# Cross-attention scores on four row tiles into four banks, and a transformer's shift product and norm chain one step later

## The chip, the cores and the metric

The kernel runs on one core of a Trainium2 chip. The metric is the device time of one execution in microseconds (us); lower is better.

## The reference

The input `x` has 2 batches of 1024 rows of 256 columns, the context 2 batches of 154 rows. Four blocks follow each other, each added to `x` through a tanh gate:

```python
x = x + tanh(g_xattn[0]) * L0_xattn(layernorm(x), ctx, ctx)   # 16 heads of 16, softmax over 154 keys
x = x + tanh(g_ffn[0])   * L0_ffn(layernorm(x))               # 64 routed experts, 8 per row, and a shared one
x = x + tanh(g_xattn[1]) * L1_xattn(layernorm(x), ctx, ctx)   # the same heads; rows not selected give zero
x = x + tanh(g_ffn[1])   * L1_ffn(layernorm(x))               # two transformer layers, below
```

A cross attention is, for every head, `softmax(q k^T / 4) v`, then the output projection `Wo`. The last block has two layers, each with a local attention (8 heads of 64, a window of 128 rows and the one before it) and a gated feed-forward part. What the change touches there is `shift_token` ahead of each part, which moves the second half of the columns down by one row, and the normalisation that follows it in the second part:

```python
x = x + attention(shift_token(x) @ wqkv) @ wo
h = shift_token(x)
h = (h - h.mean(-1)) / sqrt(h.var(-1) + 1e-05) * lg + lb
a, g = split(h @ w1 + b1)
x = x + (a * gelu(g)) @ w2 + b2
```

## The kernel before

The kernel is one program with four stages: the first cross attention, the experts, the second cross attention, the transformer. The 2048 rows are 16 tiles of 128 rows. Products that need the precision of fp32 are split into a rounded high part and a low remainder and done as three products (`split_product`, whose three calls are recorded as lines 104, 105 and 106: high by high, low by high, high by low).

**`attend()` (L585)** is a software pipeline with one step per tile. A step works on three tiles: the scores of tile n, the softmax weights, value products and context of tile n-1, the normalisation and output of tile n-2. In each step the engines have written-out orders:

- TensorE: four score products into the four banks of `psS`, one bank for four heads with 128 keys each (heads 0 to 3 in bank 0 and so on; `kmain` holds each head's keys in its own 16 rows with zeros in the others, so each bank's product contracts 128 rows and runs over 512 columns, three times for the split). Each is announced by the semaphore `s_s`, and bank g waits for its own subtraction of the tile before (`s_sub`). Then the transposes of `cu`, the unnormalised context of tile n-2 (L702), once ScalarE has evacuated it; the product with the other 26 keys (rest) into a fifth bank; then, for tile n-1, transposes of the exponentials (`psT`, L730), value products into four column tiles of 32 columns (L756), the transposed context and the output product, in an order in which each evacuation has other work beside it.
- VectorE: the maxima of the four banks (L867), `normalise()` (the reciprocal of the sums and `cx`, L844), the maximum of the rest, then four subtractions (L880) with `output()` of tile n-2 after the third, then the subtraction of the rest. `output()` (L851) waits for TensorE's output product and updates `x`.
- ScalarE: the evacuation of the context to `cu` (L796), evacuations of the transposed weights to `pT` (L807) and of the context to `cxT`, in the first attention the rounding of a chunk of the transformer's weights (`high`), then the exponentials of the new tile in two halves (L820) and of the rest.
- GpSimd: the split of the queries, `xb` (x and the bias), in the first attention the low part of the weight chunk.

**`transformer()`** (stages L1804) runs 32 tiles (two layers of 16) through seven roles, each some steps behind the one before: h (input), a (projection, rotary, scores), p, q (attention output), r (norm and up projection), f and g (gated down projection of two tiles at once). f has work on odd steps, g on even ones. Lines in question:

- TensorE's step (L2078): `project()` makes the three thirds of the projection (k, q, v; 512 columns each, L104 to L106) into `psA`, then transposed weights of q, the transposed normed tile `hn` of r (L2109), up and down products (L2118 for the down product), heads, values (L2073), scores on 64-row tiles (L2178), the transposed input, the attention's output product, and last the shift product (L2185), which waits for `xm` and reads it.
- VectorE's step (L2358): the first rotation (L2363, L2367), `hn` (L2414), the second rotation, norms, evacuations and low parts, masked maxima (L2391) in two halves, between them `yo` (L2481) and `xm` (L2485, the sum of x and the attention's output), then in the second layer the update of x (L2492), the copies into `hs` (L2496, L2497), the two norm statistics (L2499, L2502) and the reciprocal `invert` (L2405).
- GpSimd's step (L2006): weights times the reciprocals, `rl` (the inverse deviation, L2023), the two sums of the rotations (L2029), then the norms.
- ScalarE's step (L2239): evacuations and the exponentials (L2255).

SP issues the loads; the second layer's `wqkv` and the rotary table are loaded in the middle of the transformer.

Of the kernel before, what the change touches and what calls it, by code (L numbers as in the profile page):

```python
# [26 lines left out]
P = 128  # L27
# [157 lines left out]
def project(nc, keep, A, pre, layer, qT, kmain, krest, vmain, vrest, woT, gbo, kept):  # L185
# [5 lines left out]
    with ExitStack() as ctx:  # L191
# [269 lines left out]
        def _(dve):  # L461
# [36 lines left out]
            if select:  # L498
# [12 lines left out]
                for m in range(KC):  # L511
                    heads = slice(m * HC, (m + 1) * HC)
                    for b in range(B):
                        dve.tensor_scalar(ksel[:, m, b, heads], hmask[:], kbar[:, m, b:b + 1], 1.0 / KEYS,
                                          ALU.mult, ALU.mult)
                    ins = dve.tensor_copy(qsel[:, m, heads], hmask[:])
# [68 lines left out]
def attend(nc, keep, pre, layer, qT, kmain, krest, vmain, vrest, woT, gbo, kept, A, split, early):  # L585
# [3 lines left out]
    with ExitStack() as ctx:  # L589
# [70 lines left out]
        def _(pool):  # L660
            pool.memset(pr[:].rearrange("p b h w -> p (b h w)"), 0.0).then_inc(s_z, 1)

            def step(i, b):
                n = B * i + b
                i1, a, n1, have1 = lagged(i, b, 1)
                if not isinstance(i, int) or i < TB:
                    queries = qT[:, :, bass.ts(i + b * TB, P)]
                    wait(pool, s_s, 5 * n - 5)
# [18 lines left out]
        def _(pe):  # L687
            def step(i, b):
# [3 lines left out]
                if not isinstance(i, int) or i < TB:  # L692
                    pe.wait_ge(s_q1, 2 * n + 2)
                    for g in range(NG):
                        m, h0 = g * HB // HC, g * HB % HC
                        wait(pe, s_sub, 5 * n - 4 + g)
                        keys = [part[:, b, m, h0:h0 + HB, :].rearrange("p h k -> p (h k)") for part in kmain]
                        split_product(pe, psS[:, g, :], [((q1[:, b, m, :], q1l[:, b, m, :]), keys)]).then_inc(s_s, 1)
# [5 lines left out]
                if not isinstance(i, int) or i < TB:  # L704
                    wait(pe, s_sub, 5 * n)
                    for m in range(KC):
                        keys = [part[:, b, m].rearrange("p h w -> p (h w)") for part in krest]
                        mm = split_product(pe, psS[:, NG, m * HC * RW:(m + 1) * HC * RW],
# [118 lines left out]
        def _(dve):  # L827
# [3 lines left out]
            def step(i, b):  # L831
# [32 lines left out]
                if live:  # L864
                    for g in range(NG):
                        dve.wait_ge(s_s, 5 * n + g + 1)
# [4 lines left out]
                    dve.wait_ge(s_s, 5 * n + NG + 1)  # L871
# [6 lines left out]
                    for g in range(NG):  # L878
# [4 lines left out]
                        if have2 and g == 2:  # L883
                            output()
                    dve.tensor_tensor(pr[:, b, :, 0:KREST], rests, mx[:, b, :, None].to_broadcast([P, H, KREST]),
                                      ALU.subtract).then_inc(s_sub, 1)
                if have2 and not live:
                    normalise()
                    output()
# [933 lines left out]
def transformer(nc, keep, A, split, early):  # L1823
# [3 lines left out]
    with ExitStack() as ctx:  # L1827
# [137 lines left out]
        def _(pool):  # L1965
# [40 lines left out]
            def step(h, a, p, q, r, f, g):  # L2006
# [13 lines left out]

                if r.live:
# [4 lines left out]
                if a.live:  # L2026
                    for j, done in ((0, s_k1), (1, s_qr)):
                        pool.wait_ge(s_t, 2 * a.n + j + 1)
                        pool.tensor_tensor(ta[:, j, :], ta[:, j, :], tb[:, j, :], ALU.add).then_inc(done, 1)  # L2029
# [34 lines left out]
        def _(pe):  # L2064
# [13 lines left out]
            def step(h, a, p, q, r, f, g):  # L2078
                def project():
                    pe.wait_ge(s_he, a.n + 1)  # L2080
                    wait(pe, s_qke, 2 * a.n)
                    for j, third in enumerate((1, 0, 2)):
# [100 lines left out]
                def shift():  # L2183
                    pe.wait_ge(s_xm, q.n + 1)
                    mm = pe.matmul(psA[:, 2, 0:P], tf.shift[:], xm[:, q.s, P:D], start=True, stop=q.first)  # L2185
                    if not q.first:
                        mm = pe.matmul(psA[:, 2, 0:P], tf.last[:], xm[:, (q.s - 2) % UN, P:D], start=False, stop=True)
                    mm.then_inc(s_sh, 1)

                if a.live:  # L2190
                    project()
                if q.live:
                    transpose_weights()
                if r.live:
# [28 lines left out]
                if q.live:  # L2223
                    output()
                    shift()
# [110 lines left out]
        def _(dve):  # L2336
# [21 lines left out]
            def step(h, a, p, q, r, f, g):  # L2358
# [52 lines left out]
                if r.live:  # L2411
                    dve.wait_ge(s_rl, 2 * r.n + 2)
                    wait(dve, s_nt, r.n)
                    dve.tensor_scalar(hn[:], hs[:], mv[:, 0:1], rl[:], ALU.subtract, ALU.mult).then_inc(s_hn, 1)  # L2414
                if a.live:
                    dve.wait_ge(s_qkv, 3 * a.n + 2)
                    rotate(1)
# [29 lines left out]
                if g.live:  # L2447
# [3 lines left out]
                                      tf.b2[:, g.layer, None, :].to_broadcast([P, B, D]), ALU.add).then_inc(s_yf, 1)  # L2451
                if a.live:
# [26 lines left out]
                if g.live:  # L2479
                    dve.wait_ge(s_yf, g.w + 1)  # L2480
# [117 lines left out]
```

## Time and profile before

| | us |
|---|---|
| median of 3 runs | 1995.71 |
| lowest and highest | 1994.01, 1999.34 |
| profiled execution | 1994.69 |
| its span in the trace | 1992.9 |
| TensorE matmul, busy | 1650.1 (83%) |
| TensorE weight load, busy | 1260.0 (63%) |
| VectorE, busy | 1187.7 (60%) |
| GpSimd, busy | 905.3 (45%) |
| ScalarE, busy | 882.6 (44%) |

The mean granted clock of TensorE is 0.934 of full speed. The busy time says how long an engine had an instruction running; weight loads overlap matmuls. The shares are means over the four stages, so each stage has to be read by itself. In the trace, PE is TensorE's matmul, PEld its weight load, DVE VectorE, ACT ScalarE and POOL GpSimd. The first cross attention's tiles run from about 75 to 237 us of the span, the experts to about 1035, the second attention to about 1206, the transformer from about 1215 to the end.

### The profile page before, as it was taken

The numbers are of one execution on the slowest core, as the hardware profiler recorded it, in microseconds if no ns is written. First come the engines' busy times: TensorE is split into PE (matmuls) and PEld (weight loads), VectorE is DVE, ScalarE is ACT, GpSimd is POOL, SyncE is SP. The second block draws the span as 40 slices with busy tenths as digits, with TensorE's granted clock in tenths as the row PEclk, the third lists the DMA queues.
The fourth block names the chain that finished last, engine by engine and source line by source line (L and its number), as shares of the span: only waits on it lengthen the run. The fifth ranks groups of instructions, "written<-read, shape, count | busy, mean of one in ns | idle before, by whom it ended". The sixth has DMA issues, their size and how long they took to land. (4 is left out here: it accounts for less than half of the span.)

```text
span 1992.9 us, 34501 instructions
## 1 busy us (share of the span) xinstructions
PE 1650.1 (83%) x10796; PEld 1260.0 (63%) x10797; DVE 1187.7 (60%) x3305; ACT 882.6 (44%) x2065; POOL 905.3 (45%) x918
## 2 busy tenths in 40 slices
PE   3899876799999999904429995799999989999985
PEld 2577633577777777602117773588888778888874
DVE  6577569433333333378677774777667766777652
ACT  1466531233333333301105552566666656666651
POOL 4233242477777777504011114555554545545530
PEclk8999988899999999957759998899999999999998
DMA  2233222166665547381020003000000220000001
GB/s 75 97 115 124 89 98 65 54 198 201 220 210 179 179 145 251 121 337 33 0 80 10 1 2 98 1 2 1 1 1 2 86 78 15 1 1 2 1 1 43
DMA packets 84958, 160.40 MB, mean 80 GB/s; under 512 B 19372, under 2 KB 61408, under 8 KB 81760
## 3 DMA queue, kind: packets, MB, share of 16 engines
q1 hardware_dynamic: 66016, 103.69, 15.7%
q0 software_dynamic: 18816, 55.07, 8.4%
q8 instruction: 73, 1.20, 0.2%
q14 instruction: 53, 0.43, 0.1%
HBM read 115.81 MB, written 42.81 MB: 80 GB/s over the span
## 5 line engine op out<-in xcount | busy, mean ns | idle before, releaser
L1583 PE MATMUL ex_psG<-dp_wgu,ex_xT 128*128 x672 | 244.2, 486 | 0.2
L1626 DVE TENSOR_TENSOR ex_hd<-ex_sg,ex_psG 128x176 f32<-128x176 f32 x168 | 56.8, 338 | 279.0 <-ACT ex_sg L1613 279.0
L1556 POOL DMA_INDIRECT moe_outs<-ex_yo,ex_idxs x168 | 165.9, 988 | 87.8 <-issue 53.5
L1550 POOL DMA_INDIRECT ex_xg<-moe_rows,ex_idxb x168 | 163.2, 971 | 52.1 <-issue 44.5
L1589 PE MATMUL ex_psD<-dp_wd,ex_hT 128*128 x672 | 172.6, 379 | 0.6 <-ACT ex_hT L1608 0.6
L2255 ACT ACTIVATE tf_pm<-tf_pm,tl_nb,tl_rqk 128x256 f32<-128x256 f32 x256 | 151.3, 596 | 15.5 <-DVE tl_nb L2398 15.2
L1589 PEld LDWEIGHTS ex_psD<-dp_wd,ex_hT 128*128 128x128 f32 x672 | 127.7, 190 | 44.7 <-issue 0.8
L1583 PEld LDWEIGHTS ex_psG<-dp_wgu,ex_xT 128*128 128x128 f32 x672 | 114.4, 190 | 63.9 <-issue 14.5
L807 ACT ACTIVATE ad_pT<-ad_psT 128x512 f32<-128x512 f32 x160 | 92.0, 596 | 118.4 <-PE ad_psT L730 118.4
L2023 POOL TENSOR_TENSOR tl_rl<-tl_mv,tf_eps 128x1 f32<-128x1 f32 x32 | 6.5, 204 | 284.1 <-DVE tl_mv L2502 284.1
L677 POOL TENSOR_TENSOR ad_xb<-keep_x_sb,at_gbo 128x256 f32<-128x256 f32 x32 | 23.2, 726 | 230.4 <-DVE keep_x_sb L851 230.4
L1603 ACT ACTIVATE ex_xT<-ex_psX 128x256 f32<-128x256 f32 x168 | 64.4, 383 | 137.0 <-PE ex_psX L1570 133.5
L1613 ACT ACTIVATE ex_sg<-ex_psG 128x176 f32<-128x176 f32 x168 | 53.3, 317 | 160.5 <-PE ex_psG L1583 160.5
L2017 POOL TENSOR_TENSOR tf_pm<-tf_pm,tl_ri 128x1024 f32<-128x1024 f32 x64 | 119.9, 1893 | 3.9 <-DVE tl_ri L2405 3.9
L104 PE MATMUL tl_psS<-tl_hnT,tf_w_hi 128*128 128x256 f32 (+1 forms) x384 | 112.5, 293 | 5.1 <-DVE tl_hnTl L2433 5.1
L106 PE MATMUL tl_psS<-tl_hnT,tf_w_lo 128*128 128x256 f32 (+1 forms) x384 | 109.8, 286 | 0.0
L105 PE MATMUL tl_psS<-tl_hnTl,tf_w_hi 128*128 128x256 f32 (+1 forms) x384 | 109.4, 285 | 0.0
L2034 POOL TENSOR_TENSOR tl_rqk<-tl_sc,keep_minus_half 128x8 f32<-128x8 f32 x64 | 105.4, 1648 | 6.4 <-DVE tl_sc L2425 5.4
L867 DVE TENSOR_REDUCE ad_mx<-ad_psS 128x4 f32<-128x512 f32 x128 | 87.5, 691 | 33.0 <-PE ad_psS L106 30.1
L2029 POOL TENSOR_TENSOR tl_ta<-tl_ta,tl_tb 128x512 f32<-128x512 f32 x64 | 84.6, 1324 | 46.1 <-DVE tl_tb L2367 46.1
L2118 PE MATMUL tl_psE<-tf_w,tf_hid 128*128 128x256 f32 (+1 forms) x384 | 95.0, 392 | 1.1 <-DVE tf_hid L2381 1.1
L2391 DVE CUSTOM_DVE_ANT_0 tf_pm<-tl_psS,tf_mask 128x256 f32<-128x256 f32 x256 | 92.8, 419 | 4.0 <-PE tl_psS L2178 4.0
(365 smaller groups left out, 4591.2 us busy)
## 6 DMA issues: line engine op xcount, KB each, us to landing
dp_wgu<-L_ffn_guT SPq DMA_DIRECT2D x64, 352.0 KB
co_a<-moe_outs SPq DMA_DIRECT2D x16, 1024.0 KB
dp_wd<-L_ffn_dT SPq DMA_DIRECT2D x64, 176.0 KB
ad_raw<-tf_split SPq DMA_DIRECT2D x16, 426.5 KB
tfw_hi<-ad_high SPq DMA_DIRECT2D x16, 426.5 KB, 2.5
tfw_lo<-ad_low SPq DMA_DIRECT2D x16, 426.5 KB, 2.9
ea_wqkv_hi<-tfw_hi SPq DMA_DIRECT2D x2, 1536.0 KB, 6.1
ea_wqkv_lo<-tfw_lo SPq DMA_DIRECT2D x2, 1536.0 KB, 9.3
```

The source lines that it names most:

```text
L104: pe.matmul(out, ah, bh, start=(first and n == 0), stop=False)
L105: pe.matmul(out, ah, bl, start=False, stop=False)
L106: mm = pe.matmul(out, al, bh, start=False, stop=(last and n == len(parts) - 1))
L1550: pool.indirect_dma_start(out=xg[:, t.s, :], out_offset=None, in_=dp.rows, in_offset=bass.IndirectOffsetOnAxis(ap=idxb[:, t.s:t.s + 1], ax ...
L1556: pool.indirect_dma_start(out=dp.outs, out_offset=bass.IndirectOffsetOnAxis(ap=idxs[:, u.s:u.s + 1], axis=0), in_=yo[:, u.s, :], in_offset ...
L1583: mm = pe.matmul(psG[:, a.par, 0:2 * EI], xT[:, a.par, k, :], wgu[:, bass.ds(expert_a % RING, 1), k, :], start=(k == 0), stop=(k == KC - 1))
L1589: mm = pe.matmul(psD[:, d.par, 0:D], hT[:, d.par, k, :], wd[:, bass.ds(expert_d % RING, 1), k, :], start=(k == 0), stop=(k == 1))
L2017: pool.tensor_tensor(pm[:, p.s % 2, heads, :], pm[:, p.s % 2, heads, :], ri[:, p.s % 2, heads, None].to_broadcast([P, IC, 2 * P]), ALU.mul ...
L2034: pool.tensor_tensor(rqk[:, a.s % 2, heads], sc[:, heads], keep.power[:, 0:HEADS], ALU.pow).then_inc(s_rq, 1)
L2118: mm = pe.matmul(psE[:, t * D:(t + 1) * D], hid[0:n, k, t * P:(t + 1) * P], tf.w2[0:n, k, :], start=(k == 0), stop=(k == FC - 1))
L2255: ins = act.activation(pm[:, t.s % 2, s, :], pm[:, t.s % 2, s, :], ACT.Exp, bias=nb[:, s:s + 1], scale=rqk[:, t.s % 2, HEADS + s:HEADS + s ...
L2391: ins = dve.tensor_tensor_reduce(pm[:, a.s % 2, s, :], scores_of(s), mask, 1.0, 3 * MASKED, ALU.add, ALU.max, mx[:, s:s + 1])
```

## The change

In the cross attentions each of the four banks of scores gets the products of one group of 32 rows (four of them, q's rows 32 g to 32 g + 31), as a 32-row by 128-column tile of TensorE: for each half m of the 256 query columns and each part of the split, four products of 256 columns (two heads of 128 keys), one in each row group, each into its own bank. That makes 24 products of 256 columns in place of 12 of 512. The heads stand in another order in the banks for it; the host permutes `Wv`, `bv` and `Wo` to match, and the two head masks in `project()` follow. All 24 are announced by one increment of `s_s`, so the first maximum waits for the last product, and TensorE waits for all four subtractions of the tile before ahead of its first product. `output()` stands behind the last subtraction.

In the transformer the shift product leaves the end of the step of role q and runs in the following step, between the k and q thirds and the v third of the projection. The copies and statistics on VectorE go with it, between the two rotations of that step, and `hn` behind the second rotation. `yo` moves up behind `yf`, and GpSimd's first sum ahead of `rl`.

```diff
@@ attend(), GpSimd and TensorE
-                    wait(pool, s_s, 5 * n - 5)
+                    wait(pool, s_s, 2 * n - 2)
...
                     pe.wait_ge(s_q1, 2 * n + 2)
-                    for g in range(NG):
-                        m, h0 = g * HB // HC, g * HB % HC
-                        wait(pe, s_sub, 5 * n - 4 + g)
-                        keys = [part[:, b, m, h0:h0 + HB, :].rearrange("p h k -> p (h k)") for part in kmain]
-                        split_product(pe, psS[:, g, :], [((q1[:, b, m, :], q1l[:, b, m, :]), keys)]).then_inc(s_s, 1)
+                    wait(pe, s_sub, 5 * n - 1)
+                    for m in range(KC):
+                        for part, (q, keys) in enumerate(((q1, kmain[0]), (q1, kmain[1]), (q1l, kmain[0]))):
+                            for g in range(NG):
+                                rows, heads = slice(RW * g, RW * (g + 1)), slice(2 * g, 2 * g + 2)
+                                mm = pe.matmul(psS[:, g, m * 2 * KMAIN:(m + 1) * 2 * KMAIN], q[rows, b, m, :],
+                                               keys[rows, b, m, heads, :].rearrange("p h k -> p (h k)"),
+                                               start=(part == 0), stop=(part == 2))
+                    mm.then_inc(s_s, 1)
...
-                        mm = split_product(pe, psS[:, NG, m * HC * RW:(m + 1) * HC * RW],
+                        mm = split_product(pe, psS[:, NG, :].rearrange("p (g m x) -> p m g x", m=KC, x=2 * RW)[:, m],
                                            [((q1[:, b, m, :], q1l[:, b, m, :]), keys)])
@@ attend(), VectorE
+                    dve.wait_ge(s_s, 2 * n + 1)
                     for g in range(NG):
-                        dve.wait_ge(s_s, 5 * n + g + 1)
...
-                        if have2 and g == 2:
-                            output()
                     dve.tensor_tensor(pr[:, b, :, 0:KREST], rests, mx[:, b, :, None].to_broadcast([P, H, KREST]),
                                       ALU.subtract).then_inc(s_sub, 1)
+                    if have2:
+                        output()
@@ transformer(), GpSimd
+                if a.live:
+                    add(0, s_k1)
                 if r.live:
                     pool.wait_ge(s_mv, r.n + 1)
...
                 if a.live:
-                    for j, done in ((0, s_k1), (1, s_qr)):
-                        pool.wait_ge(s_t, 2 * a.n + j + 1)
-                        pool.tensor_tensor(ta[:, j, :], ta[:, j, :], tb[:, j, :], ALU.add).then_inc(done, 1)
+                    add(1, s_qr)
@@ transformer(), TensorE
-                    for j, third in enumerate((1, 0, 2)):
+                    for j, third in ((0, 1), (1, 0)) if part == 0 else ((2, 2),):
...
                 if a.live:
-                    project()
+                    project(0)
+                if r.live:
+                    shift()
                 if q.live:
                     transpose_weights()
+                if a.live:
+                    project(1)
                 if r.live:
                     transpose_normed()
...
                 if q.live:
                     output()
-                    shift()
@@ transformer(), VectorE
                     rotate(0)
                 if r.live:
+                    dve.wait_ge(s_sh, r.n + 1)
+                    wait(dve, s_hn, r.n)
+                    dve.tensor_copy(hs[:, 0:P], xm[:, r.s, 0:P])
+                    dve.tensor_copy(hs[:, P:D], psA[:, 2, 0:P]).then_inc(s_hs, 1)
+                    dve.wait_ge(s_hs, r.n + 1)
+                    dve.bn_stats(st[:], hs[:]).then_inc(s_st, 1)
+                    dve.wait_ge(s_st, r.n + 1)
+                    dve.nop(nofuse=True)
+                    dve.bn_aggr(mv[:], st[:]).then_inc(s_mv, 1)
+                if a.live:
+                    dve.wait_ge(s_qkv, 3 * a.n + 2)
+                    rotate(1)
+                if r.live:
                     dve.wait_ge(s_rl, 2 * r.n + 2)
                     wait(dve, s_nt, r.n)
                     dve.tensor_scalar(hn[:], hs[:], mv[:, 0:1], rl[:], ALU.subtract, ALU.mult).then_inc(s_hn, 1)
-                if a.live:
-                    dve.wait_ge(s_qkv, 3 * a.n + 2)
-                    rotate(1)
...
                                       tf.b2[:, g.layer, None, :].to_broadcast([P, B, D]), ALU.add).then_inc(s_yf, 1)
+                    dve.wait_ge(s_yf, g.w + 1)
+                    dve.tensor_tensor(both, yf[:], xm[:, g.s:g.s + 2, :], ALU.add).then_inc(s_yo, 1)
...
-                if g.live:
-                    dve.wait_ge(s_yf, g.w + 1)
-                    dve.tensor_tensor(both, yf[:], xm[:, g.s:g.s + 2, :], ALU.add).then_inc(s_yo, 1)
...
-                if q.live:
-                    dve.wait_ge(s_sh, q.n + 1)
-                    wait(dve, s_hn, q.n)
-                    dve.tensor_copy(hs[:, 0:P], xm[:, q.s, 0:P])
-                    dve.tensor_copy(hs[:, P:D], psA[:, 2, 0:P]).then_inc(s_hs, 1)
-                    dve.wait_ge(s_hs, q.n + 1)
-                    dve.bn_stats(st[:], hs[:]).then_inc(s_st, 1)
-                    dve.wait_ge(s_st, q.n + 1)
-                    dve.nop(nofuse=True)
-                    dve.bn_aggr(mv[:], st[:]).then_inc(s_mv, 1)
@@ the host's layout()
+    places = np.arange(D).reshape(KC, NG, 2 * DH).swapaxes(0, 1).reshape(-1)
     for layer in range(2):
+        a[f"L{layer}_xattn_Wv"] = a[f"L{layer}_xattn_Wv"][places]
+        a[f"L{layer}_xattn_bv"] = a[f"L{layer}_xattn_bv"][places]
+        a[f"L{layer}_xattn_Wo"] = a[f"L{layer}_xattn_Wo"][:, places]
```

## Rows read from the trace of the kernel before

**Rows 1.** Busy time by stretch: us, PE (count) PEld DVE ACT POOL, clock, DMA, GB/s.

```profile
82.00:237.00 155.00, 145.37 (x1239) 112.17 (x1238) 111.01 (x223) 99.39 (x159) 54.28 (x55) 1.00 0.34 120
...
1290.00:1990.00 700.00, 636.06 (x5060) 550.91 (x5057) 465.16 (x1431) 418.45 (x1044) 344.91 (x294) 0.98 0.05 16
```

**Rows 2.** Timeline of a first-attention step: start, us, instruction, [idle before it, releaser].

```profile
115.16 0.48 PE L104 MATMUL ad_psS<-at_kmain,ad_q 128*128 128x512 f32 x1
...
115.57 1.06 ACT L820 ACTIVATE ad_pm<-ad_pm 128x1024 f32<-128x1024 f32 x1 [0.17 <-DVE ad_pm L880]
...
116.14 2.75 DVE L867 TENSOR_REDUCE ad_mx<-ad_psS 128x4 f32<-128x512 f32 x4
...
116.98 0.57 ACT L796 ACTIVATE ad_cu<-ad_psO 128x512 f32<-128x512 f32 x1
...
117.77 0.59 PEld L702 LDWEIGHTS ad_psO<-keep_ident,ad_cu 128*128 128x128 f32 x4
...
119.09 0.42 DVE L844 TENSOR_TENSOR ad_cx<-ad_psO,ad_rc 128x256 f32<-128x256 f32 x1
...
120.53 0.42 PE L756 MATMUL ad_psO<-ad_pT,at_vmain 128*32 128x128 f32 x8 [0.34 <-ACT ad_pT L807]
...
126.03 0.48 PE L104 MATMUL ad_psS<-at_kmain,ad_q 128*128 128x512 f32 x1
```

**Rows 3.** Timeline of a second-attention step, same columns.

```profile
1127.94 0.48 PE L104 MATMUL ad_psS<-at_kmain,ad_q 128*128 128x512 f32 x1
...
1128.35 1.06 ACT L820 ACTIVATE ad_pm<-ad_pm 128x1024 f32<-128x1024 f32 x1 [0.97 <-DVE ad_pm L880]
...
1132.08 0.42 DVE L844 TENSOR_TENSOR ad_cx<-ad_psO,ad_rc 128x256 f32<-128x256 f32 x1
...
1133.31 0.43 PE L756 MATMUL ad_psO<-ad_pT,at_vmain 128*32 128x128 f32 x8 [0.34 <-ACT ad_pT L807]
```

**Rows 4.** Timeline of TensorE: the transformer's last value products, then scores on 64-row tiles.

```profile
1364.94 0.28 PE L2073 MATMUL tl_psE<-tf_pTs,tl_v 128*64 128x128 f32 x2
1365.36 0.39 PE L2178 MATMUL tl_psS<-tl_kTs,tl_qTs 64*128 64x256 f32 x2
1365.55 0.31 PE L2178 MATMUL tl_psS<-tl_kTl,tl_qTs 64*128 64x256 f32 x2
1365.67 0.31 PE L2178 MATMUL tl_psS<-tl_kTs,tl_qTl 64*128 64x256 f32 x2
```

**Rows 5.** TensorE's waits, 1215 to 1995 us: waiter, releaser, total us, times, longest.

```profile
PE tl_psA L2185 <- DVE tl_xm L2485: 22.6, 32, 1.0
```

**Rows 6.** Timeline around the end of an odd transformer step.

```profile
1414.94 0.19 ACT L2255 ACTIVATION_READ_ACCUMULATOR tf_pm<-tf_pm,tl_nb,tl_rqk 128x1 f32 x1
...
1415.38 0.69 DVE L2363 TENSOR_TENSOR tl_ta<-tl_psA,ea_rots 128x512 f32<-128x512 f32 x1
...
1419.13 0.25 PEld L2109 LDWEIGHTS tl_psA<-keep_ident,tl_hn 128*128 128x128 f32 x2
```

**Rows 7.** Timeline around the end of an even transformer step.

```profile
1389.27 0.30 PEld L2185 LDWEIGHTS tl_psA<-tl_xm,tf_shift 128*128 128x128 f32 x2 [1.18 <-DVE tl_xm L2485]
...
1389.74 0.48 PE L104 MATMUL tl_psA<-ea_wqkv_hi,tl_hT 128*128 128x512 f32 x1
...
1390.11 0.19 ACT L2255 ACTIVATION_READ_ACCUMULATOR tf_pm<-tf_pm,tl_nb,tl_rqk 128x1 f32 x1
...
1390.71 0.23 DVE L2496 COPY tl_hs<-tl_xm 128x128 f32<-128x128 f32 x1
...
1391.90 0.69 DVE L2363 TENSOR_TENSOR tl_ta<-tl_psA,ea_rots 128x512 f32<-128x512 f32 x1
...
1393.17 0.40 DVE L2414 TENSOR_SCALAR tl_hn<-tl_hs,tl_mv,tl_rl 128x256 f32<-128x256 f32 x1
...
1395.65 0.25 PEld L2109 LDWEIGHTS tl_psA<-keep_ident,tl_hn 128*128 128x128 f32 x2
```

**Rows 8.** Timeline of VectorE in the second layer.

```profile
1703.40 0.75 DVE L2492 SCALAR_TENSOR_TENSOR keep_x_sb<-tf_y,keep_gates,keep_x_sb 128x512 f32<-128x512 f32 x1
```

## What I predict, and from what

> **What bounds the kernel now.** I read the busy time by stretch first, then single steps of the three stretches that the change touches as timelines, then the totals of who waited for whom. TensorE is the engine to follow in all of them: it works 145.37 of 155 us in the first attention and 636.06 of 700 us in the transformer, at a granted clock of 1.00 and 0.98 (2.4 GHz nearly throughout), while VectorE has 111.01 and 465.16 us [rows 1]. So its stalls and what ends them set the time. But a busy engine says nothing of *which* wait will end last when its own work shrinks; for that I walk each step.
>
> A step of the first attention takes 10.87 us (115.16 to 126.03) [rows 2]. In it the score products run to about 117.7 us; the transposes of `cu` are loaded at 117.77, right behind them, though ScalarE had `cu` ready at 117.55 (116.98 + 0.57). ScalarE's exponentials before that stood 0.17 us for VectorE's subtraction, which stands behind `output()` of the tile before. VectorE's maxima start at 116.14, after the first of four banks, and `cx` is done at 119.51 (119.09 + 0.42). The value products (L756) begin at 120.53, 5.37 us into the step, released by the evacuation of the transposed weights; from there 5.50 us go to the next step in a chain of transposes and evacuations that the change leaves alone. The second attention has the same step (5.37 us from 1127.94 to 1133.31), only that the exponentials stand 0.97 us for the subtraction and `cx` is done at 1132.50 [rows 3].
>
> In the transformer, TensorE's largest single wait is that of the shift product for `xm`: 22.6 us in 32 times [rows 5].
>
> **Row tiles.** Removed: 12 products of 512 columns per tile, some 2.7 us of TensorE. Added: 24 of 256 columns, six rounds of four tiles. The trace has no 32-row tiles; the nearest row is the transformer's scores on two 64-row tiles, where a pair of 256 columns starts every 0.12 us (1365.55 to 1365.67) [rows 4]. Bounds of a round of four: 0.12 us if all four overlap, 0.24 us if only pairs do; not below, since 256 columns in one tile need that 0.12. The four column tiles of 32 columns at L756 take 0.42 us for eight products of 128 columns (120.53) [rows 2], about the 0.39 that the first pair of 256 columns takes (1365.36), so fours do overlap here; I take 0.13. The weights of a tile are 128 columns there and 32 here, which is why 0.24 stays in the range. A change of tile shape costs too: the first pair of the transformer's scores starts 0.42 us after the last value product (1364.94 to 1365.36) where 0.12 is usual, so 0.30 us more at the entry [rows 4]; the exit falls into the wait for `cu`.
>
> The Trainium skill, TensorEngine Tiling (Array Packing), Key Properties, says that changing the tiling mode drains the engine; the trace agrees, by these 0.30 us. The Trainium skill, TensorE: Matmul & The Clock Gate, "Measured speedup vs the span model", gives 3.07 times for four row tiles; that would be 2.73 / 3.07 = 0.89 us, a round of 0.15 in place of 0.13, and a sum about 3 us smaller; no run here shows it yet.
>
> Now what ends last. One semaphore stands for all four banks, so the maxima wait for the whole product. Start of the scores to start of the maxima: 0.08 (the slow first round) + 5 x 0.13 + 0.10 (to the last product of the sixth) + 0.35 (its 0.28 to 0.31 us and the release) = 1.18 us, where 0.98 stands now. From there to `cx` done takes 119.51 - 116.14 = 3.37 us in the first attention and, with one product more, 3.58 in the second; the value products need `cx`. That gives 1.18 + 3.37 + 0.10 = 4.65, with the drain 4.95 against 5.37: **0.42 us** per step. The other chain, over `cu`: with `output()` behind the subtractions the exponentials wait no more, 0.26 us (0.17 and the lost overlap), and 0.18 us is the time that `cu` lies ready now: 0.45 us, just behind. In the second attention `cu` comes 1.2 us earlier, but `cx` sets the step: 4.86 + 0.30 = 5.16, **0.21 us**. So a product shortened by 1.9 us pays 0.2 to 0.4, as the maxima no longer run beside it. The stretch has 14 such steps per attention (tiles 2 to 15): 14 x 0.63 = 8.8 us. The last tile of each attention, where TensorE only waits for the exponentials, gains their wait once, 0.17 + 0.97 = 1.1 us. Ends: at 0.12 and no drain 14 x (0.45 + 0.57) = 14.3 us gained; at 0.24, 14 x (0.24 + 0.45) = 9.7 us lost.
>
> The wait for all four subtractions costs nothing in steady state (they end 8 us into a step of 10.4); in the second tile it eats what the first tile gains. Behind TensorE's wait nothing else stands on its queue that could run. Moving `output()` last on VectorE makes GpSimd's `xb` and `low` no later than now, since `output()` waits for its product either way. The queries' buffers are freed by the same event. The rest product keeps its six products and writes runs of 64 columns in place of 256 in a row: nothing at best, six times 0.12 = 0.7 us at worst; no row has a strided output, I take 0. The host's permutation and the two head masks in `project()` cost nothing that the timeline could show: a few columns each.
>
> **The transformer.** The shift (0.47 us, 1389.27 to 1389.74) stays on TensorE; removed is its wait. TensorE could start the next projection 1.18 us earlier and the shift's 0.47 later in the step [rows 7]. But the norm chain that VectorE ran beside that projection (hs copies, statistics: 1390.71 to 1391.90, less the reciprocal's 0.1: 1.09 us) moves between the two rotations, and `hn` behind the second. From the first rotation to `hn`: 1.27 (1391.90 to 1393.17) now; 1.27 + 1.09 + 1.27 = 3.63 after. GpSimd's first sum now goes ahead of `rl`; it ends as the second rotation does, so `hn` is VectorE's matter.
>
> *Even to odd step* (the projection at 1389.74). The first rotation follows `invert`, which needs the fourth exponential, 1390.30 (1390.11 + 0.19); so it starts at 1390.44 in place of 1391.90, `hn` is done at 1390.44 + 3.63 + 0.40 = 1394.47, and TensorE by its own work (1388.12 + 5.91 + 0.47) gets to the transposes of `hn` at 1394.5, against 1395.65 [rows 7]. The gated up product follows through ScalarE and VectorE with the same delay: 1.05 us gained. This needs `yo` out of the way of `xm`; it goes into VectorE's idle time while it waits for ScalarE's `qTs`, so it is free, and about 0.1 us if that idle time shrinks. In the second layer the final update of x (0.75 us) still stands ahead of `invert` [rows 8]: 1.05 - 0.66 = 0.39.
>
> *Odd to even step*. ScalarE reloads a table before its exponentials there; the fourth ends at 1415.13. The first rotation can move only from 1415.38 to 1415.27; today the norm chain fills just that wait. `hn` is then done at 1415.27 + 3.63 + 0.40 = 1419.30, TensorE takes it at 1419.4 instead of 1419.13 [rows 6]: 0.3 us **lost**. The wait for `xm` becomes a wait for `hn`.
>
> Fourteen boundaries are odd to even with a projection, 13 even to odd, of those eight with a first-layer down product and five with a second-layer one. At two of the eight (steps 17 and 19) the rotary table or the reloaded weights end last; the later third of the projection also issues the load of the second layer's wqkv later, which the rotary table waits behind on SP's queue. I count nothing for these two. Sum: 6 x 1.05 + 5 x 0.39 - 14 x 0.3 = 4 us gained. Bounds: the whole wait, 22.6 us, gained; some 9 us lost (below).
>
> **Sum.** 8.8 + 1.1 + 4 = 13.9 us. The profiled execution took 1994.69 us (span 1992.9), 1 us under the median of the three, 1995.71. 1994.69 - 13.9 = 1981 us.
>
> **Rivals.** *Only pairs of row tiles overlap* (the slower end): the place is the score product, the price 0.69 us per pair of steps of the two attentions; it decides from a round of 0.17 (second attention) or 0.20 us (first). For it: 128 weight columns per tile, never shown for fours. Against: L756. Time: 1994.7 + 9.7 - 1.1 - 4 = 1999 us, and more if even pairs suffer. *VectorE doesn't start the first rotation earlier*: then `hn` is 0.3 to 0.4 us late at all 25 boundaries, 9 us: 1994.7 - 9.9 + 9 = 1994 us. For it: the odd boundary, where this is so. *The whole wait for xm is recovered* because `hn` keeps up: 1994.7 - 9.9 - 22.6 = 1962 us; against it the order on VectorE. *The strided rest product costs 0.7 us*: the first attention's `cu` chain then loses 0.25 per step, the second has cover: 1990 us.
>
> **How the numbers follow.** Forecast 0.55, pairs only 0.13, rotation not earlier 0.12, wait recovered 0.08, strided output 0.08, the rest 0.04 elsewhere. The forecast's own range is 1974 to 1988; the range to hold 8 in 10 goes from the recovered wait, 1962, to just beyond pairs only, 2000. About 0.3% (6 us) is what a measurement of this kernel can tell from no change. Faster by more: 0.50 of the forecast, 0.08 and some of the rest, 0.60. Slower by more: pairs only at its worse end, with the late rotation on top, 0.10. Same: 0.30.
>
> **What would show it.** Right: rounds of four 32-row products about 0.13 us apart; maxima starting 1.2 us into the step; value products released by `cx`; steps of about 10.45 and 10.66 us; no wait of the shift product for `xm`, but one of TensorE for `hn` at each odd to even boundary; even to odd 1 us shorter in the first layer. Wrong: rounds of 0.2 or more; value products still released by the evacuation; waits for `hn` at every boundary or at none; a lower granted clock in the attentions.

## The result and the profile after

The changed kernel took 1977.68 us (median, 1976.12 to 1978.51) against 1995.7: a ratio of 0.9906, interval 0.9889 to 0.9924. Forecast were 1981 us and a range of 1962 to 2000. The profiled execution took 1977.68 us with a span of 1976.0, where the span was 1992.9. Cut at the same instructions of both traces (the evacuation of the first and the last `cu` of each attention), those 16.9 us divide so:

| stretch | before, us | after, us | difference |
|---|---|---|---|
| to the first `cu` of attention 1 | 84.58 | 84.04 | -0.5 |
| attention 1, first to last `cu` | 160.28 | 151.91 | -8.4 |
| to the first `cu` of attention 2 | 808.26 | 811.97 | +3.7 |
| attention 2, first to last `cu` | 161.03 | 148.87 | -12.2 |
| from there to the end | 778.75 | 779.21 | +0.5 |

So between these marks the attentions gave 20.5 us where 9.9 were forecast, the transformer gave nothing where 4 were, and 3.7 went where nothing was; 1.6 of these 3.7 belong to the start of the second attention, and 2.0 lie ahead of the experts' first product, in code that the change leaves alone (both below). The busy time by stretch (us, PE, PEld, DVE, ACT, POOL, clock, DMA share, GB/s) answers to [rows 1]:

```profile
82.00:237.00 155.00, 129.51 (x1476) 97.49 (x1475) 109.00 (x228) 101.15 (x165) 53.72 (x55) 1.00 0.35 123
...
1290.00:1990.00 700.00, 623.26 (x4947) 536.68 (x4944) 467.76 (x1392) 405.12 (x1012) 340.90 (x286) 0.98 0.05 17
```

TensorE lost 16 us of work in the first attention's 155 us, though that stretch now holds some 15 steps in place of 14. A step of the second attention, which answers to [rows 3] (timeline, from 1117.39 to 1127.47):

```profile
1117.39 0.39 PE L699 MATMUL ad_psS<-at_kmain,ad_q 32*128 32x256 f32 x4
1117.61 0.29 PE L699 MATMUL ad_psS<-at_kmainl,ad_q 32*128 32x256 f32 x4
1117.73 0.29 PE L699 MATMUL ad_psS<-at_kmain,ad_q1l 32*128 32x256 f32 x4
...
1118.09 0.28 PE L699 MATMUL ad_psS<-at_kmain,ad_q1l 32*128 32x256 f32 x4
...
1118.42 2.48 DVE L871 TENSOR_REDUCE ad_mx<-ad_psS 128x4 f32<-128x512 f32 x4 [1.43 <-PE ad_psS L699]
1118.58 0.65 PE L706 MATMUL ad_psO<-keep_ident,ad_cu 128*128 128x128 f32 x4 [0.21 <-ACT ad_cu L800]
...
1121.32 0.42 DVE L848 TENSOR_TENSOR ad_cx<-ad_psO,ad_rc 128x256 f32<-128x256 f32 x1
...
1121.79 0.42 PE L760 MATMUL ad_psO<-ad_pT,at_vmain 128*32 128x128 f32 x8 [0.96 <-DVE ad_cx L848]
...
1126.38 1.16 PE L780 MATMUL ad_psO<-ad_pT,at_vrest 128*128 128x128 f32 x8
...
1127.47 0.39 PE L699 MATMUL ad_psS<-at_kmain,ad_q 32*128 32x256 f32 x4
```

The four row tiles overlap: rounds start 0.12 us apart (0.22 for the first), and from the first product's start to the last one's end it takes 0.98 us (1117.39 to 1118.37) where it took 3.00 (115.16 to 118.16 in the step of [rows 2]), 3.06 times less. The Trainium skill, TensorE: Matmul & The Clock Gate, "Measured speedup vs the span model", gives 3.07 times for four row tiles at 512 columns; the trace agrees with it at 256. The product of the rest, with its strided output, takes 0.96 us for its six products as before. The value products are released by `cx`, as forecast. The step takes 10.08 us; its fellows agree to 0.02. In the first attention a step takes 10.26 us, and there TensorE waits for ScalarE's `cu`, before the value products for an evacuation:

```profile
113.46 0.39 PE L699 MATMUL ad_psS<-at_kmain,ad_q 32*128 32x256 f32 x4
...
115.45 0.66 PE L706 MATMUL ad_psO<-keep_ident,ad_cu 128*128 128x128 f32 x4 [1.01 <-ACT ad_cu L800]
...
118.04 0.42 PE L760 MATMUL ad_psO<-ad_pT,at_vmain 128*32 128x128 f32 x8 [0.34 <-ACT ad_pT L811]
```

In the transformer the wait for `xm` is gone but for three times; others stand in its place. TensorE's waits (line, releaser: us, times, longest; from 1198 us), which answer to [rows 5]:

```profile
PE tl_psA L2118 <- DVE tl_hn L2439: 16.4, 24, 2.9
PE tl_psE L2081 <- DVE tf_pTs L2387: 9.5, 14, 0.7
PE tl_psS L2187 <- DVE tl_kTl L2482: 8.9, 16, 1.4
...
PE tl_psA L104 <- DMA tf_wo_lo<-tfw_lo: 5.6, 1, 5.6
...
PE tl_psA L2194 <- DVE tl_xm L2506: 1.5, 3, 0.5
```

### The profile page after: what moved, and what is told of

Same layout as the page of the kernel before. It is cut to its first block and busy times, and to the rows that moved or that the text cites. A ratio compares the mean times of both kernels' runs of the same rounds, so it can differ in the third digit from the quotient of the medians.

```text
span 1976.0 us, 35269 instructions
## 1 busy us (share of the span) xinstructions
PE 1607.5 (81%) x11180; PEld 1219.4 (62%) x11181; DVE 1194.9 (60%) x3305; ACT 878.1 (44%) x2065; POOL 911.5 (46%) x918
## 5 line engine op out<-in xcount | busy, mean ns | idle before, releaser
L2021 POOL TENSOR_TENSOR tf_pm<-tf_pm,tl_ri 128x1024 f32<-128x1024 f32 x64 | 126.1, 1990 | 3.9 <-DVE tl_ri L2417 3.9
L871 DVE TENSOR_REDUCE ad_mx<-ad_psS 128x4 f32<-128x512 f32 x128 | 79.5, 683 | 69.9 <-PE ad_psS L699 69.9
L104 PE MATMUL tl_psA<-ea_wqkv_hi,tl_hT 128*128 128x512 f32 x192 | 84.7, 441 | 16.5 <-POOL tl_xm L2008 6.5
```

The source lines that it names most:

```text
L104: pe.matmul(out, ah, bh, start=(first and n == 0), stop=False)
L2021: pool.tensor_tensor(pm[:, p.s % 2, heads, :], pm[:, p.s % 2, heads, :], ri[:, p.s % 2, heads, None].to_broadcast([P, IC, 2 * P]), ALU.mul ...
```

## The experiments

Times of steps are those between two starts of TensorE's projection (transformer) or two evacuations of `cu` (attentions). A long step is one with an up product (23.47 us before in the first layer, 23.63 in the second), a short one has the down product (19.92).

**The attentions' part alone.** The transformer is that of before.

> The attentions' part of the change, with the transformer as before. If the whole gain comes from the attentions and the transformer's part gives and takes alike: some 17 us less than before, 1978 us, steps of 10.26 and 10.08 us in the two attentions. If the transformer's part gains 4 us, as the prediction had it: 1982 us or more.

1976.56 us, ratio 0.9911 (0.9894 to 0.9927), span 1974.1; steps of 10.26 and 10.08 us. The whole gain is the attentions'.

**The transformer's part alone.**

> The transformer's part alone, with the attentions as before. If it gives back at the change of layers and in the last steps what it gains in between (4.0 us gained over the first layer's steps, 2.4 lost at the second layer's start, 1.6 gained, 2.7 lost at the end): 1994 us, within 1.5 us of before. If it gains 4 us net: 1991 us.

1994.31 us, ratio 0.9991 (0.9982 to 1.0001). The long steps of the first layer are 0.66 us shorter (22.81), the short ones 0.11 longer (20.03); in the second layer 0.28 and 0.11. The step at the change of layers is 2.26 us longer, and from the last projection to the end it takes 95.55 us where 92.62 stood. It gives back what it gains.

**`output()` last, in the old attentions.**

```diff
-                        if have2 and g == 2:
-                            output()
...
+                    if have2:
+                        output()
```

> Before, with output() behind the last subtraction in both attentions and nothing else. If TensorE's score products end last (they run 0.2 us longer than cu takes), the exponentials stop waiting and the steps stay 10.87 us: no change. If the exponentials' wait of 0.17 and 0.97 us is on the path: steps of 10.6 and 9.9 us, some 17 us less.

Steps of 10.87 us as before, span 1994.7. With whole-array scores the exponentials' wait lay off the path.

**Row tiles, but `output()` between the subtractions.**

> The attentions' part alone, but output() again between the third and the fourth subtraction. If the exponentials' wait for the subtraction decides once the row tiles have made the scores short (cu then ends last in the first attention): steps of some 10.5 us in the first attention and some 10.5 in the second, 10 us more than the attentions' part alone, 1986 us. If the chain over the maxima and cx sets both steps, as the prediction had it for the second: steps of 10.26 and 10.08 us, no change.

Steps of 10.53 us in both attentions, 1989.53 us. The exponentials wait again, and TensorE waits for `cu` 0.9 us a step in the second attention too. So the two edits are worth something only together: the tiles alone give 0.34 us a step, `output()` alone nothing, both 0.61 and 0.79.

**The second attention's start.** After the change it takes 23.1 us from the copy of the mask of kept rows (`at_kept`) to the first `cu`, 21.5 before. The second tile's products wait for all four subtractions of the first, and the granted clock is down when they come. Timeline and busy time by stretch, after the change, the timeline first:

```profile
1036.31 0.59 PE L699 MATMUL ad_psS<-at_kmain,ad_q 32*128 32x256 f32 x4 [4.78 <-DVE ad_pm L884]
```

and the busy time, with the clock at 0.50 (1.2 GHz) in both stretches:

```profile
1029.00:1036.00 7.00, 2.53 (x26) 2.01 (x22) 5.85 (x10) 1.00 (x1) 2.95 (x5) 0.50 0.90 373
1036.00:1042.00 6.00, 5.69 (x47) 4.79 (x48) 4.58 (x10) 2.75 (x5) 1.12 (x2) 0.50 0.83 187
```

Before, the wait was 1.71 us and the clock 1.00: there it rose while the 12 long products of the first tile ran (0.63 us each, then 0.39). In the changed kernel's record it had been at 0.50 since ahead of the first tile's scores and stayed there through both stretches. The experiment puts products without use into the wait:

```diff
+                    if layer == 1 and isinstance(i, int) and n == 1:
+                        for _ in range(18):
+                            pe.matmul(psT[:, 0, :], kmain[0][:, 0, 0, 0, :],
+                                      kmain[0][:, 0, 0, 0:HB, :].rearrange("p h k -> p (h k)"), start=True, stop=True)
                     wait(pe, s_sub, 5 * n - 1)
```

> The changed kernel, with 18 products of 512 columns without use on TensorE ahead of the second tile's scores in the second attention, where it waits 4.8 us for the subtractions. If the second attention's start takes 1.6 us longer than before the change (23.1 against 21.5 us from the kept mask to the first cu) because the granted clock, 1.00 there before, fell back to 0.50 in this wait: granted clock 1.00 and about 1.5 us less, 21.6 us. If the longer wait itself costs it: 23.1 us or more.

21.62 us from the mask to the first `cu`. In this run the second tile's products and what follows them ran at full clock:

```profile
1034.00:1038.00 4.00, 3.80 (x43) 2.97 (x41) 2.49 (x6) 2.10 (x4) 0.79 (x2) 1.00 0.96 212
```

So the new wait itself costs nothing there; the low clock costs 1.5 us. The whole took 1971.97 us in a single run; what it lies under the changed kernel beyond these 1.5 us comes from stretches without an edit.

**The layer change.** TensorE waits for the second layer's `wo` at the head of a step whose last product needs it. Timelines of SP and TensorE and busy time by stretch after the change, the clock 0.64:

```profile
1590.21 0.33 SPq L1780 DMA_DIRECT2D tf_wo_hi<-tfw_hi  x1
...
1595.76 0.80 PE L104 MATMUL tl_psA<-ea_wqkv_hi,tl_hT 128*128 128x512 f32 x1 [5.58 <-DMA tf_wo_lo<-tfw_lo]
```

```profile
1595.70:1600.00 4.30, 4.24 (x12) 3.44 (x13) 1.20 (x3) 0.00 (x0) 0.00 (x0) 0.64 0.00 0
```

Before, that wait was 3.07 us:

```profile
1609.02 0.33 SPq L1776 DMA_DIRECT2D tf_wo_hi<-tfw_hi  x1
...
1613.75 0.80 PE L104 MATMUL tl_psA<-ea_wqkv_hi,tl_hT 128*128 128x512 f32 x1 [3.07 <-DMA tf_wo_lo<-tfw_lo]
```

TensorE comes to the wait equally late in the step ahead of it, 20.2 us in. But SP issues this load when the first layer's last output product is done. Before, that was 18.5 us into the step, and the wait for `xm` and the shift product then ran under the load; now the shift and the delays of that step stand ahead of the issue, at 20.2 us. So 1.7 us of the longer wait come from the later issue. The rest is the load itself, 5.55 us from issue to the projection in place of 4.73; the run with the products in the wait, whose transformer is the same, has 4.79. The edit:

```diff
-                19: lambda: pe.wait_ge(s_wout, 64),
...
+                    if q.n == NT:
+                        pe.wait_ge(s_wout, 64)
                     mm = split_product(pe, psA[:, 2, D:2 * D], [
```

> The changed kernel, with TensorE's wait for the second layer's output weights moved from the start of the step of its first output product to just ahead of that product. If the 5.6 us at the head of that step are the load alone, whose cover (the wait for xm and the shift, 1.7 us) the change took away: 5.6 us less, 1972 us. If the rotary table or xm ends next: under 2 us less.

1965.53 us, ratio to before 0.9844 (0.9828 to 0.9861): 12 us under the changed kernel. The step is 20.06 us in place of 25.80 and the next one 23.13 in place of 25.18, as the clock no longer falls in the wait:

```profile
1587.00:1592.00 5.00, 5.00 (x33) 4.44 (x32) 4.57 (x21) 4.58 (x14) 1.09 (x1) 1.00 0.61 210
```

Of the 11.5 us of span 7.8 are these two steps. The rest lies mostly in stretches with no edit near: 2.1 us ahead of the experts' first product, 1.65 in the first step of the new layer, where the granted clock was 0.87 and 0.85 for 12 us of the changed kernel's record and 1.00 in this one, and 0.9 in the last steps, less 1.2 lost ahead of the first `cu`. That part may not come each time. This is the fastest of all versions.

**`yo` moved up, alone.** The order of before otherwise.

> Before, with the sum yo of the gated part moved up behind yf and nothing else. If xm then waits for TensorE's output product alone, it is 0.25 to 0.35 us earlier at the 13 boundaries where a down product ran: 3 to 4 us less. If that sum was all that made the long steps shorter, 0.66 us in each of eight and 0.28 in five: 6.7 us less. If the wait for xm was not on the path: nothing.

2009.0 us, ratio 1.007 (1.0053 to 1.0086): 13 us slower, which none of the three expectations had. In nine of the 13 short steps with a projection behind them the sum takes about 2.4 us; eight of them are 1.1 us longer, and the ninth, at the change of layers, 2.7. The last steps take 2.7 us more. Timelines of VectorE and GpSimd in one:

```profile
1382.41 2.35 DVE L2453 TENSOR_TENSOR tf_y<-tl_yf,tl_xm 128x512 f32<-128x512 f32 x1
...
1382.33 1.89 POOL L2017 TENSOR_TENSOR tf_pm<-tf_pm,tl_ri 128x1024 f32<-128x1024 f32 x1
```

The sum took 2.35 us where 0.68 is usual, when a product of GpSimd's had started 0.03 to 0.09 us ahead of it; the queries' and keys' low parts queue behind it. It ends 0.55 us after that product's end (1.8 us into the sum here), as if it ran only then. Where it took 0.8 to 1.2, the step was 0.1 to 0.5 us shorter than before. The Trainium skill, SBUF — State Buffer, "Who interferes with whom", says that a VectorE instruction with two SBUF inputs contends with a GpSimd instruction that reads SBUF, and that issue order decides who blocks; the trace agrees, by these 2.35 us. In the changed kernel the sum takes 1.30 us (1.58 twice), as GpSimd's product, begun 1.13 us ahead of it, runs for another 0.75:

```profile
1365.25 1.30 DVE L2475 TENSOR_TENSOR tf_y<-tl_yf,tl_xm 128x512 f32<-128x512 f32 x1
1366.48 0.68 DVE L2479 TENSOR_TENSOR tl_qTl<-tl_psA,tl_qTs 128x512 fp32r<-128x512 f32 x1
...
1367.81 0.39 PE L2187 MATMUL tl_psS<-tl_kTs,tl_qTs 64*128 64x256 f32 x2 [0.40 <-DVE tl_kTl L2482]
```

**`yo` back ahead of `xm`, in the changed kernel.**

> The changed kernel, with the sum yo back ahead of xm, where it stood. If the moved sum, 1.30 us beside GpSimd's product in place of 0.68, delays the queries' low part and the scores by 0.47 us in each short step: short steps of 19.6 us in place of 20.04, and the long ones up to 0.34 us longer than 22.80, as the first rotation comes later: up to 6 us less, no more than 2 if the long steps lose theirs. If the move was free, as the prediction had it: short steps stay at 20.04 and the long ones lose 0.3 us or more.

1974.73 us in a single run. The sum takes 0.68 us again, the short steps are 19.79 (0.25 shorter), the long ones 22.97 (0.17 longer) and 23.60 (0.25 longer in the second layer). The move was nearly free on balance, though not for the reason given.

**`yo` behind the keys' low part.**

> The changed kernel, with the sum yo right behind the low part of the keys, where VectorE waits 0.9 us for the heads and GpSimd's product is over. If the collision with GpSimd's product and the place ahead of the queries' low part cost the 0.47 us: yo takes 0.7 us, short steps 19.6 us and long ones 22.80: 6 us less than the changed kernel over 13 steps. If another wait ends last there: short steps stay at 20.04.

1978.16 us in a single run: refuted. The sum still took 1.33 us, since GpSimd's product ran on for 0.78 us at the new place too. The short steps stayed at 20.01, and the long ones of the first layer grew to 23.89; in these the copy of `xm` into `hs` took 1.33 us in place of 0.23, as in the next two runs.

**The shift product late for some tiles only**, with the `wo` wait moved as above.

```diff
+        def late(x):
+            return x.n % 2 == 1 and x.n < STEPS_TF - 3
...
+                if r.live and late(r):
+                    shift(r)
...
+                    if not late(q):
+                        shift(q)
```

> As the run before, and the shift product and norm chain in the following step only for odd tiles up to the 27th (whose norm falls into a long step, which got 0.66 and 0.28 us shorter); even tiles and the last ones as before the change. If the steps are independent: the short steps lose their 0.12 us, the last steps their 2.7, 4.3 us less than the run before, 1968 us. If an early chain ahead of a late one delays it: no better than the run before.

1967.97 us, no better than the run with that wait alone. Short and long steps sum to 42.48 us at best (18.54 + 23.94, against 42.84), but three pairs to 43.57, and in these the copy of `xm` into `hs` took 1.33 us in place of 0.23.

**Four edits together**: the `wo` wait, `yo` behind the keys' low part, the clock kept up, the last three tiles' shift early.

> The changed kernel with four edits together: the wait for the second layer's output weights just ahead of their product, the sum yo behind the keys' low part, the clock kept up ahead of the second attention's second tile, and the shift of the last three tiles at the end of their own step. If they add: 1977.7 - 5.6 - 6 - 1.5 - 2 = 1963 us, and 1959 if the step after the second layer's start gives another 3.7 us as it did in the run with that wait alone. If they share what they recover: no better than the run with that wait alone, 1965.5 us.

1969.39 us, ratio 0.9874 (0.9857 to 0.989). They don't add: in the first layer the long steps take 23.90. The second attention's start takes 20.7 us and the step at the change of layers 20.0, but the last steps 94.0 us, against 93.8 in the run whose shift stayed late, so the early shift gave nothing there. GpSimd's first sum started 0.03 us ahead of the copy:

```profile
1371.83 1.28 POOL L2034 TENSOR_TENSOR tl_ta<-tl_ta,tl_tb 128x512 f32<-128x512 f32 x1 [5.95 <-DVE tl_tb L2407]
...
1371.86 1.33 DVE L2386 COPY tl_hs<-tl_xm 128x128 f32<-128x128 f32 x1
```

In the changed kernel the copy is first, by 0.12 us:

```profile
1374.66 0.23 DVE L2426 COPY tl_hs<-tl_xm 128x128 f32<-128x128 f32 x1
...
1374.78 1.28 POOL L2027 TENSOR_TENSOR tl_ta<-tl_ta,tl_tb 128x512 f32<-128x512 f32 x1 [6.13 <-DVE tl_tb L2379]
```

**The copy ahead of the first rotation**, on top of those four.

```diff
+                if r.live and late(r):
+                    dve.wait_ge(s_xm, r.n + 1)
+                    wait(dve, s_hn, r.n)
+                    dve.tensor_copy(hs[:, 0:P], xm[:, r.s, 0:P])
                 if a.live:
                     wait(dve, s_qkt, 2 * a.n)
                     dve.wait_ge(s_qkv, 3 * a.n + 1)
                     rotate(0)
```

> The run with all four edits, and the copy of xm into hs, which stands between the two rotations, moved ahead of the first one. In that run the copy took 1.32 us in place of 0.23 in the long steps of the first layer, where GpSimd's sum of the first rotation starts just before it, and these steps took 23.90 us in place of 22.80. If the collision of the two is the cause: the copy takes 0.2 us everywhere, the long steps 22.8 us, and the time is some 7 to 8 us under that run, 1961 us. If the steps are longer for another reason: 23.9 us and 1969 us again.

The copy took about 0.21 us in every step and the long steps of the first layer 22.79, as the collision has it. The whole took 1988.78 us (ratio 0.9969, 0.9957 to 0.9981), since the next instruction of that kind, `hn`, now meets GpSimd's second sum: 1.48 us in place of 0.40 in all short steps, which are 20.95 us long, and in the second layer's long ones.

```profile
1356.80 1.48 DVE L2398 TENSOR_SCALAR tl_hn<-tl_hs,tl_mv,tl_rl 128x256 f32<-128x256 f32 x1
...
1356.87 1.26 POOL L2034 TENSOR_TENSOR tl_ta<-tl_ta,tl_tb 128x512 f32<-128x512 f32 x1
```

The Trainium skill, SBUF — State Buffer, "Who interferes with whom", says that a copy and a tensor_scalar can both enter modes that take the ports shared with GpSimd; the trace agrees by the rows of this run and the one before. In the changed kernel `hn` starts 0.17 us ahead of that sum and takes 0.40.

## Where the prediction held and where it failed

The sign held by its mechanism, the time in part by luck: the attentions gave 10.6 us more than forecast, the transformer's stretch 3.5 less (4 forecast, 0.5 gained), and 3.7 went between the attentions, where nothing was forecast. Of the rivals, *only pairs overlap* fell by the rounds of 0.12 us, *strided output* by the rest product's 0.96 us, *rotation not earlier* and *the whole wait recovered* by the steps below.

- *Row tiles overlap, `cx` ends last* ([rows 2 to 4]): held in the second attention. The size was off: a step gained 0.79 us, not 0.21. Three terms of the sum: the four maxima now run through in 2.48 us and end with `cx` 3.32 us after their start (1118.42 to 1121.74), not 3.58, since before each of them waited for its bank (2.75 us in [rows 2], 0.69 each, three products of 0.23); the maxima start 1.03 us after the scores, not 1.18; the drain costs 0.17 (from the last value products to the next scores 1.09 us, 1126.38 to 1127.47, against 0.92 before, 125.11 to 126.03), not 0.30. With 0.05 at the release of the value products, and 0.18 for the growth of the rest of the step (5.50 to 5.68 us, the 0.17 among it) in place of the 0.30, that makes 0.15 + 0.26 + 0.05 + 0.30 - 0.18 = 0.58 us, the whole miss.
- *In the first attention `cx` sets the step, `cu` just behind*: the other way round. The chain over `cu` is the longer one there, and the value products are still released by the evacuation, which the prediction had listed as a sign of being wrong. They begin 4.58 us into the step (113.46 to 118.04) in place of 5.37: 0.79 us gained where 0.45 was forecast for this chain, and 0.61 net of the 0.18. The two exponentials run in 2.00 us without a gap, and TensorE takes `cu` 0.05 us after it is ready; how the missing 0.34 us divide is not shown. So the first attention has the longer steps (10.26 against 10.08 us), where the forecast had the shorter (10.45 against 10.66). That `output()` pays here, and only with short scores, is shown by the two runs on it.
- *The semaphore for all four banks costs only in the second tile*: the wait was there, but the price was put on the wait and lay in the clock, which stayed low in it (1.5 us, shown). At the other end of this attention the clock also fell sooner: the last output product took 2.07 us in place of 1.13. The remaining loss between the attentions, 2.0 us, lies ahead of the experts' first product: 140.2 us from the last `cu` of the first attention, 138.2 before. It is not the change's: with the same changed attention, the run of the attentions' part alone took 137.9 us and the run with the products in the wait 140.3. Over the first 21 us of the router's work the granted clock was 0.80, 0.85, 0.85 and 0.79 in these four; what decides that stays open.
- *Even to odd boundary, 1.05 us gained*: TensorE reaches the transposes of `hn` 1.14 us earlier. In terms of steps: the end of a short step loses 1.61 us (wait, shift, start), the start of a long one takes the shift's 0.47. *Odd to even, 0.3 lost*: 0.11 lost, with a wait of 0.54 us for `hn`, where 0.3 lateness was forecast. Both mechanisms held. In the second layer the long steps wait for `hn` too, 0.22 to 0.26 us, and gain 0.28 us in place of the first layer's 0.66: 0.38 less, where 0.66 less was forecast.
- *`yo` is free in VectorE's idle time*: a step that failed. It was counted as free, or 0.1 us at most, from the length it had at its old place, without asking what runs beside it on GpSimd. It takes 1.30, and the low parts behind it come later, so that the scores wait 0.40 us for the keys; a short step ends 0.47 us later than the boundaries alone give (in the step +1.73, of which 1.26 at the heads' transposes). The run that puts it back gets 0.25 of it, and loses 0.17 to 0.25 in the long step.
- *"I count nothing for these two"*: the load that mattered was not the rotary table but `wo`. It is issued behind the output product, and the shift now stands ahead of that: 2.4 us lost around the change of layers, 1.7 of them by the later issue.
- *Left out*: the last steps, 95.36 against 92.62 us from the last projection to the end. Of these 2.7 us, 1.55 arise in that projection's own step, whose `xm` starts 20.07 us in, not 18.52. This is the lengthening of every short step, which elsewhere the earlier start of the next projection pays back; here none follows. The moved norm chain by itself costs nothing there: from `xm` to `hn` two of the last tiles take 3.3 us before and after. The other 1.2 us are not all the change's: with the same transformer, two other runs took 94.2 and 94.5 us.

So the forecast 4 us came out as 0.5: some 4.0 gained over the first layer's steps (1.0 of it in the third and fourth, which differ by as much between runs of one order), 1.6 over the second's, 2.4 and 2.7 lost at the two ends.

## What to carry to other kernels

Where a product is shortened whose consumers ran beside it, follow the consumers: their time, paced by the product before, shrinks too, and an edit elsewhere (here `output()`) may pay only once the product is short. When an instruction that waits is moved, list what ran beside its wait, loads and the clock among it, and what is issued only behind its new place; and put the other waits where their data is used. And before moving a VectorE operation between SBUF tiles, read what GpSimd runs at the new place.

## What the runs showed that was not expected

A VectorE operation on SBUF took two to six times its time beside GpSimd's tensor_tensor: 2.35 for 0.68 us, 1.33 for 0.23, 1.48 for 0.40. Which of the two waits hangs on hundredths of a microsecond: 0.12 us ahead of GpSimd's sum the copy took 0.23, 0.03 us behind it 1.33; `hn` took 1.48 although its record begins 0.07 us ahead. An order that is faster by the sum of its parts can so come out 19 us slower, as the last run did against the one before it. And a long wait of TensorE can cost twice, once itself and once in the low clock after it: 5.74 and 2.05 us came back at the change of layers when a wait of 5.58 was gone.
